# Second of four attentions, block by block: exponentials turned before the division, values and sums by 32x32 tiles

## What was changed

The exponentials are no longer summed and scaled ahead of the turn: VectorE turns them as they come (block_turn). TensorE reads the turned 32x32 blocks directly (block_values): 64 products give the values and 64, with a tile of ones, the sums, each with a 32x32 stationary tile and 32 moving columns, one PSUM bank for each block of tokens. VectorE takes the reciprocal of the sums, 128x128, and multiplies (divide, which the third attention already had for its own layout). The table of diagonal blocks, its clearing by GpSimd and the copies into it by ScalarE are gone. The bias of the values is no longer added behind the values but ahead of them, as a one-row product. A tile for the third attention shares its memory with RD. The four ORDER strings are others.

```diff
                 ("b1_2", EXPERTS2 * CHUNKS2), ("s_in", 1), ("s_down", 1)]
 VECTORS, VECTOR_COLS = column_plan(VECTOR_ITEMS)
-ROW_ITEMS = [("bo0", P), ("bo1", P), ("bo2", P), ("bv2", P), ("br2", EXPERTS2)]
+ROW_ITEMS = [("bo0", P), ("bo1", P), ("bo2", P), ("bv1", P), ("bv2", P), ("br2", EXPERTS2)]
 ROWS, ROW_COLS = column_plan(ROW_ITEMS)
 CONST_ITEMS = [("ident", P), ("in_quad", QUADS), ("in_quad_scaled", QUADS), ("pick", QUADS), ("ones", P), ("cos", P), ("sin", P), ("twist", P),
                ("before4", 16), ("before16", 256), ("upto8", 64)]
...
             G.halfmax = sb(n("minus_half_maxima"), [2, QUADS, BLOCK])
-            G.halfmax_T = sb(n("minus_half_maxima_T"), [2, P])
             G.VB = sb(n("VB"), [PER, QUADS, 4 * 40])
             G.P = sb(n("P"), [HEADS, P])
@@ -281,6 +280,7 @@
             G.partsT = sb(n("weight_parts_T"), [PER, P], BF16)
             G.xfT = sb(n("x_fp4_T"), [PER, P], BF16)
             G.RD = sb(n("RD"), [2, P])
+            G.halfmax_T = G.RD
             G.sums = sb(n("sums"), [2, HEADS])
             G.ctx_sum = sb(n("ctx_sum"), [PER])
             G.nmax = sb(n("minus_maxima"), [HEADS])
...
@@ -503,9 +502,9 @@
                     G.kT_ready = small_T(G, s, G.b[2 * s], W(f"wk{layer}"), G.ctxT, None, 1 if layer == 2 else None)
                     bank = G.b[2 * s + 1]
                     claim(bank)
-                    last = mm(bank.t[:, 0:P], G.ctxT[:, s, :], W(f"wv{layer}"), start=True, stop=layer != 2)
-                    if layer == 2:
-                        last = mm(bank.t[:, 0:P], ones_row, R("bv2"), start=False, stop=True)
+                    last = mm(bank.t[:, 0:P], G.ctxT[:, s, :], W(f"wv{layer}"), start=True, stop=layer == 3)
+                    if layer != 3:
+                        last = mm(bank.t[:, 0:P], ones_row, R(f"bv{layer}"), start=False, stop=True)
                     last.then_inc(*bank.hand("scalar"))
                     G.v_ready = [bank.last]
                 def small_q(G, s, layer):
...
@@ -628,23 +627,36 @@
                     last.then_inc(*G.b[3].hand("vector"))
                     for bank in G.b[0:3]:
                         bank.last = G.b[3].last
-                def pv_small(G, layer):
+                def block_values(G):
 
                     for w in G.v_ready:
                         pe.wait_ge(*w)
-                    if layer == 1:
-
-                        pe.wait_ge(*G.block_T.next())
-                    else:
-                        pe.wait_ge(*G.b[0].last)
+                    for bank in G.b:
+                        claim(bank)
+                    pe.wait_ge(*G.block_T.next())
+                    turned = flat(G.QT[:, 0:4, :]).rearrange("p (h q) -> p h q", h=HEADS)
+                    for at, blocks in ((0, lambda qd: G.VB[:, 0, qd, :]), (BLOCK, lambda qd: ones_blocks)):
+                        for j in range(4):
+                            for b in range(BLOCKS):
+                                own = slice(BLOCK * b, BLOCK * b + BLOCK)
+                                for qd in range(QUADS):
+                                    last = mm(G.psum[32 * qd:32 * qd + 32, b, at:at + BLOCK], blocks(qd)[own, 32 * j:32 * j + 32],
+                                              turned[own, 4 * qd + j, :], start=j == 0, stop=j == 3, tile_position=(BLOCK * b, 32 * qd))
+                    last.then_inc(*G.b[3].hand("vector"))
+                    for bank in G.b[0:3]:
+                        bank.last = G.b[3].last
+                    G.o_ready = [G.b[3].last]
+                def pv_small(G):
+
+                    for w in G.v_ready:
+                        pe.wait_ge(*w)
                     bank = G.b[0]
                     claim(bank)
-                    if layer == 3:
-                        mm(bank.t[:, 0:P], W("wv3"), G.ctx_sum[:, 0:1].broadcast_to([P, P]), start=True, stop=False)
+                    mm(bank.t[:, 0:P], W("wv3"), G.ctx_sum[:, 0:1].broadcast_to([P, P]), start=True, stop=False)
                     for j in range(4):
                         for qd in range(QUADS):
                             last = mm(bank.t[32 * qd:32 * qd + 32, 0:P], G.VB[:, 0, qd, 32 * j:32 * j + 32], G.PT[:, 4 * qd + j, :],
-                                      start=j == 0 and layer != 3, stop=j == 3)
+                                      start=False, stop=j == 3)
                     last.then_inc(*bank.hand("vector"))
                     G.o_ready = [bank.last]
                 def project(G, layer):
@@ -774,6 +786,7 @@
                             yield
                             yield
                             yield
+                            block_values(G)
                         else:
                             for w in G.qT_ready + G.kT_ready:
                                 pe.wait_ge(*w)
...
@@ -783,7 +796,7 @@
                             G.b[1].last = G.b[2].last = G.b[3].last = None
                             yield
                             yield
-                        pv_small(G, layer)
+                            pv_small(G)
                         yield
                         project(G, layer)
                         yield
...
@@ -1068,12 +1081,14 @@
                         dve.wait_ge(*G.scored.next())
                     dve.tensor_reduce(G.halfmax[:, p, 2 * p:2 * p + 2, 0:4], G.psum[:, 2 * p:2 * p + 2, :].rearrange("p q (j k) -> p q j k", j=4), AX,
                                       ALU.max, negate=True).then_inc(*G.half_maxed.up())
-                def divide(G):
-
-                    num, den = G.b[0], G.b[1]
-                    dve.wait_ge(*den.filled["vector"].next())
-                    yield from then(dve.reciprocal(G.RD[:, 0, :], den.t[:, 0:P]))
-                    yield from then(dve.tensor_tensor(G.OT[:, 0, :], num.t[:, 0:P], G.RD[:, 0, :], ALU.mult), den.emptied["vector"])
+                def divide(G, layer):
+
+                    bank = G.b[1] if layer == 2 else G.b[3]
+                    num, den = (G.b[0].t[:, 0:P], G.b[1].t[:, 0:P]) if layer == 2 else (G.psum[:, :, 0:BLOCK], G.psum[:, :, BLOCK:2 * BLOCK])
+                    part = lambda t: t if layer == 2 else t.rearrange("p (b q) -> p b q", b=BLOCKS)
+                    dve.wait_ge(*bank.filled["vector"].next())
+                    yield from then(dve.reciprocal(part(G.RD[:, 0, :]), den))
+                    yield from then(dve.tensor_tensor(part(G.OT[:, 0, :]), num, part(G.RD[:, 0, :]), ALU.mult), bank.emptied["vector"])
                 def maxima(G, p):
 
                     bank = G.b[2 * p + 1]
...
@@ -1105,22 +1120,14 @@
                     dve.sem_inc(G.maxed.semaphore, G.maxed.up()[1])
                 def block_rows(G):
                     return G.OT[:, 0:4, :].rearrange("p a b -> p (a b)").rearrange("p (h k) -> p h k", h=HEADS)
-                def block_probs(G):
+                def block_turn(G):
 
                     dve.wait_ge(*G.exped.next())
-                    e = block_rows(G)
-                    yield from then(dve.tensor_reduce(G.sums[:, 0], e, AX, ALU.add))
-                    yield from then(dve.reciprocal(G.sums[:, 1], G.sums[:, 0]))
-                    yield from then(dve.tensor_tensor(e, e, G.sums[:, 1].unsqueeze(2).broadcast_to([P, HEADS, BLOCK]), ALU.mult))
-                    dve.transpose(flat(G.QT[:, 0:4, :]), flat(G.OT[:, 0:4, :])).then_inc(*G.maxed.up())
-                def store_O(G, layer):
+                    dve.transpose(flat(G.QT[:, 0:4, :]), flat(G.OT[:, 0:4, :])).then_inc(*G.block_T.up())
+                def store_O(G):
                     bank = G.b[0]
                     dve.wait_ge(*bank.filled["vector"].next())
-                    if layer == 3:
-                        ins = dve.tensor_scalar(G.OT[:, 0, :], bank.t[:, 0:P], 0.5, None, ALU.mult)
-                    else:
-                        ins = dve.tensor_scalar(G.OT[:, 0, :], bank.t[:, 0:P], V(f"bv{layer}"), None, ALU.add)
-                    ins.then_inc(*bank.emptied["vector"].up())
+                    dve.tensor_scalar(G.OT[:, 0, :], bank.t[:, 0:P], 0.5, None, ALU.mult).then_inc(*bank.emptied["vector"].up())
                 def make_mask(G):
 
                     dve.wait_ge(G.x_in, 16)
...
@@ -1226,13 +1233,14 @@
                         if layer == 1:
                             yield from block_scores(G)
                             yield
-                            yield from block_probs(G)
-                            yield
-                            yield
+                            block_turn(G)
+                            yield
+                            yield
+                            yield from divide(G, layer)
                         else:
                             yield
                             yield
-                        store_O(G, layer)
+                            store_O(G)
                         yield
                         yield
                         yield from update(G)
...
@@ -1526,11 +1534,6 @@
```

(43 more changed lines are left out.)

## The program it belongs to

```python
x = x + jnp.tanh(g_xattn[1]) * _L1_xattn_ref(ctx_1024, ctx_1024, _layernorm(x, axis=-1), mask_1_bf1, 32, ...)
...
v = values @ Wv.T + bv
k = keys @ Wk.T + bk
q = query @ Wq.T + bq
v = v.reshape(n, vlen // block_size, block_size, H, HD)
...
energy = jnp.einsum('naqhd,nakhd->nhaqk', q, k)
energy = jnp.where(mask == 0, jnp.float32(-1e+20), energy)
attn = jax.nn.softmax(energy / np.sqrt(HD), axis=-1)
out = jnp.einsum('nhaqk,nakhd->naqhd', attn, v).reshape(n, qlen, H * HD)
return out @ Wo.T + bo
```

## Baseline

| | before |
|---|---|
| two timed runs | 217.64 us, 226.61 us (median 222.12 us) |
| profiled execution | 218.09 us |
| its span on the slowest core (core 6) | 216.3 us |
| spans of the 8 cores | 208.5 to 216.3 us |
| mean granted TensorE clock of the cores | 0.826 (core 6) to 0.901 (core 4) |
| busy share, core 6 | PE 79%, PEld 62%, VectorE 55%, ScalarE 34%, GpSimd 29% |
| shares of the chain that ended last | PE 61%, VectorE 21%, issue 4%, ScalarE 4% |

### One profiled run, no edit

The page is one execution under the profiler, slowest core; times in us unless marked ns, Lnnn a source line. Parts: engine busy times, 40 slices in busy tenths (PEclk is TensorE's granted clock), DMA queues, the critical chain, the costliest instruction groups (busy, mean ns, idle before and its releaser), DMA issues.

```text
span 216.3 us, 3851 instructions; the slowest of 8 cores (208.5 to 216.3 us)
## 1 busy us (share of the span) xinstructions
PE 171.6 (79%) x1447; PEld 133.4 (62%) x1448; DVE 119.6 (55%) x396; ACT 73.9 (34%) x182; POOL 62.3 (29%) x82
## 2 busy tenths in 40 slices
PE   7898999997999880598998989878999998571212
PEld 2758689985545740467887377667989996240002
DVE  0044695357313649247967830377635763579992
ACT  2053387154345232904502044122232336440111
POOL 7020010102940598054003894020000295110000
PEclk9998889999589655555799999998899999965555
DMA  6999998000000000000000000000000000000000
GB/s 129 278 275 336 338 343 281 22 0 0 3 0 0 3 2 0 0 3 2 0 3 0 0 3 0 3 0 5 0 0 3 0 0 5 0 0 2 0 0 27
DMA packets 2901, 11.16 MB, mean 52 GB/s; under 512 B 705, under 2 KB 1729, under 8 KB 2370
## 3 DMA queue, kind: packets, MB, share of 16 engines
q1 hardware_dynamic: 2882, 10.91, 16.4%
HBM read 10.77 MB, written 0.13 MB: 50 GB/s over the span
## 4 chain that ended last, share of the span: by engine, by line
PE 61%; DVE 21%; issue 4%; ACT 4%; DMA 3%; POOL 3%; SPq 2%; DVEq 0%; POOLq 0%
PE banks L927 7%; PE banks L938 7%; PE banks L457 6%; PE banks L995 4%; PE banks L660 3%; DMA rows_sb<-in_rows 3%; PE banks L606 3%; PE banks L496 2%; PE banks L520 2%; PE banks L646 2%; PE banks L477 2%; PE banks L553 2%; PE banks L579 2%; PE banks L595 2%; POOL rstd L1520 2%
## 5 line engine op out<-in xcount | busy, mean ns | idle before, releaser
L1519 POOL TENSOR_SCALAR rstd<-mean_var 128x1 f32<-128x1 f32 x16 | 3.6, 226 | 110.1 <-DVE mean_var L1013 110.1
L938 PE MATMUL banks<-xnT,weights_sb 128*128 128x128 f32 x128 | 17.9, 290 | 0.2 <-DVE PT L1400 0.2
L927 PE MATMUL banks<-weights_sb,PT 128*128 128x128 f32 x128 | 17.4, 284 | 0.0
L938 PEld LDWEIGHTS banks<-xnT,weights_sb 128*128 128x128 f32 x128 | 16.5, 203 | 0.5 <-DVE PT L1400 0.4
L927 PEld LDWEIGHTS banks<-weights_sb,PT 128*128 128x128 f32 x128 | 15.9, 198 | 1.0 <-issue 0.8
L995 PE MATMUL banks<-consts_sb 128*128 128x256 bf16 x70 | 16.0, 323 | 0.0
L1742 ACT ACTIVATE PT<-banks,vectors_sb 128x128 f32<-128x128 f32 x32 | 9.8, 364 | 18.1 <-PE banks L938 18.1
L1400 DVE TENSOR_SCALAR PT<-banks,vectors_sb 128x128 f32<-128x128 f32 x32 | 9.7, 344 | 8.9 <-PE banks L938 8.8
L646 PE MATMUL banks<-PT,VB 128*32 128x128 f32 x128 | 6.0, 348 | 8.2 <-ACT PT L1678 8.2
L1595 ACT ACTIVATE P<-banks,minus_maxima 128x128 f32<-128x128 f32 x32 | 8.6, 416 | 4.6 <-DVE minus_maxima L1081 4.6
L646 PEld LDWEIGHTS banks<-PT,VB 128*32 128x32 f32 x128 | 4.5, 139 | 9.2 <-issue 8.8
(11 more groups left out here) (289 smaller groups left out, 420.4 us busy)
## 6 DMA issues: line engine op xcount, KB each, us to landing
weights_sb<-in_weights SPq DMA_DIRECT2D x1, 2372.0 KB, 24.8
weights_sb<-in_weights SPq DMA_DIRECT2D x1, 2304.0 KB, 31.0
weights_sb<-in_weights SPq DMA_DIRECT2D x1, 1705.0 KB, 18.7
weights_sb<-in_weights SPq DMA_DIRECT2D x2, 512.0 KB, 5.6
weights_sb<-in_weights SPq DMA_DIRECT2D x1, 1024.0 KB, 10.4
setup_weights<-in_setup_w SPq DMA_DIRECT2D x1, 960.0 KB, 14.7
consts_sb<-in_consts SPq DMA_DIRECT2D x1, 360.0 KB, 7.9
consts_sb<-in_consts SPq DMA_DIRECT2D x1, 256.0 KB, 11.8
```

Source lines behind the costliest of these rows:

```text
L927: last = mm(bank.t[:, s * P:(s + 1) * P], G.PT[:, (e % 2) * 8 + PER * c + s, :], W("w2_2")[:, at:at + P], start=c == 0, stop=c == CHUNKS2 - 1)
L938: last = mm(bank.t[:, half * both:(half + 1) * both], W("w1_2")[:, at:at + P], G.xnT[:, :, :], start=True, stop=True)
```

## Expected

It took a chain through all engines at 1.2 GHz, 10.97 us, as the bound; turn 0.7, products two times 3.0 and reciprocal 0.95 made 7.65 us, saving 3.3 us, plus 0.5 for the clock: 214.0 us, between 209.5 and 218.5.

## On the chip

The kernel now needs 5.9% more time.

| | before | changed |
|---|---|---|
| median | 220.02 us (10 runs) | 233.97 us (11 runs) |
| lowest and highest | 217.64 and 229.19 us | 229.82 and 237.96 us |
| ratio, 95% interval | | 1.0589, 1.0515 to 1.0663 |
| profiled execution | 218.09 us | 236.36 us |
| its span, slowest core | 216.3 us (core 6) | 234.4 us (core 1) |

What follows compares the result with a forecast made beforehand.

Steps and rivals of the forecast that it cites:

- What the change takes away from the path: Second attention, scores to projection: sums, scaling and eight copies go; TensorE stands still about 3 us instead of 8.
- About 10 ns for each record of a small product, 3.0 us for a sequence: Second attention's value products: 256 records at 10 ns plus 0.4 us, about 3.0 us a sequence against 1.95 us.
- The strongest way to the other side, 30 ns a record: Second attention: TensorE can't keep the burst's rate over 512 instructions; 7.7 us a sequence, kernel near 223 us; chance 0.10.
- The clock would come back earlier, 0.5 us to the good: Granted clock, at 5 tenths until slice 18, may return earlier as TensorE idles less; 0.5 us added to the saving.

## Review

### Why the prediction was wrong

The prediction said 214 us, a little faster; the kernel went from 220.02 to 233.97 us, 5.9% slower. Two causes make up the loss, and each was shown alone. The first is the supply of TensorE's instructions. The changed kernel with the old order of turns, in which only the data flow is new, was 3.4% slower (1.4 to 5.4%), nearly all of it in and behind a second attention of 25.5 us where it had been 20.7 us. The second is the new order of turns. The old data flow with the new order was 4.8% slower (1.4 to 8.2%), with the third attention at 33.3 us where it had been 29.3 us and the routed stage (the second feed-forward) at 21.2 us where it had been 18.3 us. The intervals don't say which is larger, and the two don't simply add.

**What the change takes away from the path: right.** The sums, the scaling and the eight copies left, and TensorE waited for the turned exponentials for 3.2 us, where it had waited for their copies for 8.2 us; the forecast was about 3 us. With half of the small products left out the second attention took 17.4 us, 3.3 us less than before, so there was time to win here.

**About 10 ns for each record of a small product, 3.0 us for a sequence: wrong, and the step that failed.** The price came from bursts of 32 records. It nearly held for the first 170 or so: with the sums left out they came in 2.24 us, 12 ns each. Then TensorE had no instructions. A float32 product here leaves two weight loads and two matmul records, so the change put 1024 instructions in a row for the two sequences. In the changed kernel three stalls of 1.96, 1.96 and 1.92 us cut that row, and between one stall and the next lie 127 or 128 matmul records with as many weight loads, 256 instructions. From the start of one such piece to the next it was 3.76 and 3.46 us, 27 to 30 ns a matmul record. The two sequences took 12.2 us where the sum had 6.0 us. The kernel before with 1024 unused instructions of the same kind, put where TensorE was idle for 8.2 us, showed the same stalls, 1.87 to 1.98 us, and was 4.1% slower (2.8 to 5.5%). That rules out the new products' data and waits as the cause. And the trace has the supply itself: each stall ended 1.2 to 1.6 us after a packet of 16,384 bytes had landed on the queue of instructions, on all eight cores of both kernels.

The Trainium skill, "Runtime: NRT & Kernel Launch", Instruction fetch mechanics, says that the instruction memory is refilled in blocks of 16 KiB, 256 instructions, while the block before is executed. By the 256 instructions from stall to stall, and the one packet of 16,384 bytes for each, the trace agrees. It also says that crossing a block is mostly hidden because instructions are dispatched more slowly than they are filled in; here it was not, at 1.69 to 1.98 us each time, and the measurement decides.

**The strongest way to the other side, 30 ns a record: right in kind, at too low a chance.** It named TensorE's failure to keep the pace over a long row and gave about 223 us. The records came at 12 ns with stalls between them and not evenly, but with a stall a record took 27 to 30 ns. With the old order kept, the changed kernel took 225.1 us. It had a chance of 0.10. A price that is read from 32 records and used for 256 deserved more doubt than that.

**The order of turns: left out of the sum.** The strings were in the diff and the prediction gave them no term. In the third attention the new one puts the second group's turned maxima and last scores behind the first group's projection, which waits for VectorE's division. What had lain beside the first group's work then came after it, and the second group ended 7.9 to 11.8 us behind the first instead of 4.2. By itself that costs 1.5 us: on the two cores whose clock stayed at 1.00 the stage took 30.8 us instead of 29.3 us. On the other six the clock fell in it as well, on one to 0.50 from 138 to 149 us, and it took 33.5 or 34.7 us. Before, it had been 1.00 on all eight. The third attention took 29.3 us in each of the five kernels that had the old order there and 32.8 to 33.5 us in each of the three with the new one. With the old order put back from the third attention on and nothing else changed, it was 29.3 us on all eight cores.

**The clock would come back earlier, 0.5 us to the good: wrong.** In the changed kernel the granted clock stayed at 0.50 until 109.8 us, 9.6 us behind the second attention's end on core 1, as it had before (105.6 us, 9.8 us behind, on core 6). It fell again in the routed stage on six of eight cores (0.66 over 115 to 120 us on one), where before it did so on one, and in the third attention on six, where before it did so on none.

**What stays open.** With the old order put back from the routed stage on, that stage still took 21.5 us against 18.3 us before. In every kernel in which the groups left the second attention 0.8 to 1.5 us apart it took 21 us or more, and in every one with 3.3 or 7.8 us it took 18.3 or 18.4 us. That both groups then rank experts at once and TensorE idles is read from the profile, not tested; a fall of the clock isn't all of it, as 21.2 us were measured on cores without one. The third feed-forward varied by up to 5.7 us between cores of one execution, and its length goes with the clock: every core with the old order and a granted clock of 1.00 took 36.2 or 36.3 us, the changed kernel 37.3 us at 1.00 and 42.6 us at a mean of 0.84. With the old order throughout, the changed kernel still had four cores at 0.87 with 40.3 or 40.4 us. So at 1.00 the new order costs 1.1 us there, the rest goes with the clock, and what makes the clock fall there was not tested.

### What to carry to other kernels

A product's price from a short burst doesn't hold for a long row: count the instructions, weight loads included and two of each for a float32 product, and where hundreds would have to come faster than some 14 ns each, price the row by their supply (here 3.5 to 3.8 us for each 256 on the slowest core) and not by the array. Splitting a product into tiles that run beside one another saves columns but multiplies instructions, here from 128 to 1024. And a schedule is part of a change: a new order of turns needs a term of its own for every stage that it touches, above all where one in-order engine serves two groups, and it can be tested apart by giving the old kernel the new order. Of its cost in the third attention 1.5 us was there at a granted clock of 1.00, and 2.7 to 3.9 us came with a fall of the clock; so compare cores at the same granted clock before you put a stage's loss down to its instructions.

### What was not expected of the hardware

- TensorE stood still for 1.69 to 1.98 us (1.47 to 2.48 us over all cores of the four kernels with such a row) every 256 instructions in a dense row, after a first piece of some 340 instructions (170 matmul records and as many weight loads). The packets of instructions of the slowest core went from 12 to 15, as the page's part on DMA has it, first before, then changed (packets, MB, share of 16 engines):

```profile
q8 instruction: 12, 0.20, 0.3%
```

```profile
q8 instruction: 15, 0.25, 0.4%
```

- That first piece came after a wait of 3.2 us, and in the kernel with the unused products after one of 2.6 us, and was not longer than 340 to 352 instructions. The Trainium skill, "Advanced Engine Details and Errata", ISA Cache, gives TensorE 128 KB but also says that there are only 2 lines of 256 instructions; what the runs show fits the two lines, not 128 KB held ahead.
- With 32x32 tiles and 32 moving columns at a granted clock of 0.50 the records came about 12 ns apart as long as there were instructions, though each is 244 ns long.
